# Another order of the work inside a batch of the mixer: expert work in the last third, projections in other slots

## The diff under test

The expert work of the next batch took one slot per step in slots 4 to 20. It now takes every second slot from slot 41 on and ends in slot 9 of the following batch (12 steps in the last third, 5 in the first). The first batch alone does its expert work at slots 0 to 16. The slot and gate tables and the row table are now set in two places, and the batch before the last has a body of its own. The chunks of the projections and of the convolution lie in other slots, some two to a slot and some one in two slots, and the res projection of unit 0 is made one batch ahead. The last unit's output y is written over its gate buffer `res[1]`, and no longer over the first half of `x1`. `add_out` comes one slot later, and the last step that forms y of unit 0 comes two slots later. From slot 34 on the state buffers are taken two further in the turn, so that 64 slots of six buffers close on each other. The activation steps (SILU) and the step that adds to delta lie in other slots.

```diff
     TH = T // 2
     NS, NX, NY, NK, NRES = 6, 3, 2, 4, 4
     LEAD = NS + 1
-    FFN = 4
-    BACK = FFN + SL
+    SKIP = 34
+    FFN, FIRST_FFN = 41, 0
+    FILL, READ, PICK = FFN, FFN + 7, FFN - 2
+    SET = 34
+    EARLY = (J * N - READ + 1) // 2 - 1
+    BACK = 16
     ADD = BACK + NK
-    OUT = 6
-    GATE = 3
-    SILU = (8, 8, 7, 9)
-    STEP = 9
+    OUT = 7
+    GATE, COMBINE = 3, (5, 3, 3, 3)
+    SILU = {5: ((0,), 1), 25: ((), 2), 33: ((1,), None), 39: ((2,), 3), 54: ((3,), 4)}
+    STEP = {7: 1, 27: 2, 41: 3, 55: 4}
     SQUARE = 12
     SCALE = (ADD + TH, ADD + T)
-    TURN = {37: (0, 1, 2, 3), 41: (4, 5, 6, 7)}
-    TURNED = {42: (0, 1), 43: (2, 3), 46: (4, 5), 47: (6, 7)}
+    TURN = {33: (0, 1, 2, 3), 37: (4, 5, 6, 7)}
+    TURNED = {40: (0, 1), 41: (2, 3), 42: (4, 5), 43: (6, 7)}
...
     xc_now = [x1_half[1], xc[3][:], xc[2][:], xc[3][:]]
-    y_now = [xc[0][:], xc[1][:], xc[2][:], x1_half[0]]
+    y_now = [xc[0][:], xc[1][:], xc[2][:], res[1][:]]
 
     plan = {}
-    for start, branch, ahead, unit in ((0, "conv", 0, 1), (4, "res", 0, 0), (10, "ssm", 0, 2), (16, "conv", 0, 2),
-                                       (20, "res", 0, 1), (25, "ssm", 0, 3), (29, "res", 0, 2), (33, "conv", 0, 3),
-                                       (39, "res", 0, 3), (49, "ssm", 1, 0), (53, "conv", 1, 0), (57, "ssm", 1, 1)):
-        for c in range(C):
-            plan[start + c] = (branch, ahead, unit, c)
+    for branch, ahead, unit, slots in (
+            ("conv", 0, 1, (0, 1, 2, 3)),
+            ("ssm", 0, 2, (10, 12, 14, 16)),
+            ("conv", 0, 2, (18, 20, 22, 24)),
+            ("ssm", 0, 3, (25, 25, 26, 27)),
+            ("res", 0, 1, (27, 28, 28, 29)),
+            ("res", 0, 2, (29, 30, 32, 32)),
+            ("conv", 0, 3, (33, 34, 35, 36)),
+            ("res", 0, 3, (37, 38, 39, 39)),
+            ("ssm", 1, 0, (45, 46, 47, 48)),
+            ("conv", 1, 0, (49, 50, 51, 52)),
+            ("ssm", 1, 1, (53, 54, 55, 56)),
+            ("res", 1, 0, (57, 58, 59, 60)),):
+        for c, start in enumerate(slots):
+            plan.setdefault(start, []).append((branch, ahead, unit, c))
...
     def pair_landed(b, p):
 
-        i = p % (NS // 2)
-        full = len([v for v in range(J * N // 2) if v % (NS // 2) == i])
-        return pair_added[i], 16 * (b * full + p // (NS // 2) + 1)
+        i = held(2 * p) // 2
+        uses = [v for v in range(J * N // 2) if held(2 * v) // 2 == i]
+        return pair_added[i], 16 * (b * len(uses) + uses.index(p) + 1)
+
+    def held(q):
+
+        return (q + (2 if q >= SKIP else 0)) % NS
+
+    def held_before(q):
+
+        return max(v for v in range(-J * N, q) if held(v % (J * N)) == held(q))
 
     def batches(eng, body):
 
-        body(0, True, False)
-        with eng.Fori(1, NB - 1) as b:
-            body(b, False, False)
-        body(NB - 1, False, True)
+        body(0, True, True, False)
+        with eng.Fori(1, NB - 2) as b:
+            body(b, False, True, False)
+        body(NB - 2, False, False, False)
+        body(NB - 1, False, False, True)
+
+    def at_slot(v, start, end, first, more, last):
+
+        if first and 0 <= v - FIRST_FFN < end:
+            return 1, v - FIRST_FFN
+        if not last and not first and v + J * N >= start and (v + J * N - start) % 2 == 0 and (v + J * N - start) // 2 < end:
+            return 1, (v + J * N - start) // 2
+        if more and start <= v < J * N and (v - start) % 2 == 0 and (v - start) // 2 < end:
+            return 2, (v - start) // 2
+        return None
...
-        def body(b, first, last):
-            if not last:
+        def body(b, first, more, last):
+            if first:
                 for i in range(NK):
                     sp.wait_ge(back_in[i], (b + 1) * 16 * (T // NK))
                     sp.sem_inc(g.passed_sp, 1)
                 load_expert(b + 1, 0)
                 load_expert(b + 1, 1)
-            for s in range(SL):
-                if not last:
-                    store_slots(b + 1, s)
-                if not first and s >= 4 and s % 2 == 0:
-                    store_result(b - 1, s // 2 - 2)
-            if not first:
-                store_result(b - 1, G2 - 2)
             if not last:
                 sp.wait_ge(x1_turned, (b + 1) * G2)
                 sp.sem_inc(g.passed_sp, 1)
-                sp.wait_ge(out_done, count(b * G2))
-                sp.sem_inc(g.passed_sp, 1)
                 load_x(b + 1, 0)
+            for s in range(SL):
+                if not last and (first or s >= EARLY):
+                    store_slots(b + 1, s)
+                if not first and s >= SL - G2 + 2:
+                    store_result(b - 1, s - SL + G2 - 2)
+            if not first:
+                store_result(b - 1, G2 - 2)
             if not first:
                 store_result(b - 1, G2 - 1)
             if not last:
@@ -828,7 +857,16 @@
                 sp.sem_inc(g.passed_sp, 1)
                 load_x(b + 1, 1)
                 store_x1(b + 1)
+            if more:
+                load_expert(b + 2, 0)
+                load_expert(b + 2, 1)
             load_resids(b)
+            if more:
+                for i in range(NK):
+                    sp.wait_ge(back_in[i], (b + 2) * 16 * (T // NK))
+                    sp.sem_inc(g.passed_sp, 1)
+                for s in range(EARLY):
+                    store_slots(b + 2, s)
...
+                if not first or q >= PICK:
+                    item = at_slot(q, PICK, SL, False, more, last)
+                    if item:
+                        pick(b + item[0], item[1])
+                for v in (q, q + 1):
...
-        def set_now(nb):
-            for i in range(NK):
-
-                dve.wait_ge(back_in[i], nb * 16 * (T // NK))
+        def set_slots(nb):
+            for i in range(NX):
+
+                dve.wait_ge(picked_in[i], nb * 16 * len(range(i, SL, NX)))
             nc.vector.tensor_copy(slot_now[:], g.slot_token[:, bass.ds(nb, 1), :].rearrange("p a s -> p (a s)")).then_inc(now_set, 1)
             dve.wait_ge(routed_scaled, nb * SL)
             nc.vector.tensor_copy(gate_now[:], g.slot_gate[:, bass.ds(nb, 1), :].rearrange("p a s -> p (a s)")).then_inc(now_set, 1)
-            nc.vector.tensor_copy(row_now[:], g.token_row[:, bass.ds(nb, 1), :].rearrange("p a s -> p (a s)")).then_inc(now_set, 1)
+
+        def set_rows(nb):
+            for i in range(NK):
+
+                dve.wait_ge(back_in[i], nb * 16 * (T // NK))
+            nc.vector.tensor_copy(row_now[:], g.token_row[:, bass.ds(nb, 1), :].rearrange("p a s -> p (a s)")).then_inc(rows_set, 1)
...
             if q == GATE:
                 gate(b, J - 1)
+            if q == COMBINE[J - 1]:
                 combine(b, J - 1)
             if q in range(OUT, OUT + T, 2):
                 add_out(b, (q - OUT) // 2, last)
...
+                    if more and q == SET:
+                        set_slots(b + 2)
...
-                    if n == SILU[j]:
-                        gate_res(b, j)
-                    if not (last and j == J - 1):
-                        nb, nj = (b, j + 1) if j < J - 1 else (b + 1, 0)
-                        if n == SILU[j]:
-                            activate(nb, nj)
-                        if n == SILU[j] + 1:
-                            soft_exp(nb, nj)
-                        if n == SILU[j] + 2:
-                            soft_log(nb, nj)
-                        if n == SQUARE:
-                            square(nb, nj)
-                    if n == SILU[j]:
+                    gates, unit = SILU.get(q, ((), None))
+                    for gated_unit in gates:
+                        gate_res(b, gated_unit)
+                    if unit and not (last and unit == J):
+                        activate(b + unit // J, unit % J)
+                    if q in SILU:
                         both_tables()
+                    for step, at in ((soft_exp, 1), (soft_log, 2)):
+                        unit = SILU.get(q - at, ((), None))[1]
+                        if unit and not (last and unit == J):
+                            step(b + unit // J, unit % J)
+                    if n == SQUARE and not (last and j == J - 1):
+                        square(*((b, j + 1) if j < J - 1 else (b + 1, 0)))
...
-        def fill(b, v, last):
-            if not last and FFN <= v <= FFN + SL:
-                fill_bank(b + 1, v - FFN)
-
-        def body(b, first, last):
-
-            for v in range(FFN, NS):
-                fill(b, v, last)
+        def fill_first(v):
+            if FIRST_FFN <= v <= FIRST_FFN + SL:
+                fill_bank(1, v - FIRST_FFN)
+
+        def body(b, first, more, last):
+
             for j in range(J):
                 for n in range(1, N, 2):
                     q = j * N + n
@@ -1285,16 +1341,22 @@
                         if n == 1:
 
                             pe.wait_ge(gated, count((b * J + j - 1) * C + c + 1))
```

(106 more changed lines are left out.)

6 lines of the change are left out of this document (3 added, 3 removed).

## What the kernel has to compute

```python
# mixer: inner = 512 channels, 16 states per channel
xr = x @ W_in.T
x_ssm, res = xr[..., :inner], xr[..., inner:]
x_conv = silu(causal_conv4(x_ssm) + conv_b)
delta = softplus(x_conv)
A_d = exp(delta[..., None] * -exp(A_log))
Bx = x_conv * x_conv
h_t = A_d_t * h_(t-1) + Bx_t[..., None]      # scan over 2048 tokens
y_t = x_conv_t * sum(h_t, axis=-1)
y = y * silu(res) + D * x_conv
return y @ W_out.T
# experts: each of 8 experts picks 256 tokens of a batch
routed = x[b_idx, routed_indices]            # gather
outputs = einsum('ebmd,edf->ebmf', routed, experts) * gate_values
routed_back = zeros_like(x).at[b_idx, routed_indices].set(outputs)
```

## Where the time went without the edit

| What | Value |
|---|---|
| median of three runs | 4163.42 us |
| the profiled execution, time / span | 4216.15 us / 4214.4 us |
| VectorE busy, whole span | 3288.8 us (78%) |
| TensorE busy, whole span | 2922.9 us (69%) |
| ScalarE busy, whole span | 1962.2 us (47%) |
| 1500 to 1860 us, inside the mixer: TensorE, VectorE, ScalarE busy | 297.11, 321.32, 217.26 of 360 us |
| the same, TensorE's granted clock | 0.92 of full |
| expert matmul of the mixer, 7 batches (L1201) | 115.9 us |
| output projection, 8 batches (L1260) | 197.4 us |

### Its profile

The page is one execution under the profiler, slowest core; times in us unless marked ns, Lnnn a source line. Parts: engine busy times, 40 slices in busy tenths (PEclk is TensorE's granted clock), DMA queues, the critical chain, the costliest instruction groups (busy, mean ns, idle before and its releaser), DMA issues. The chain is left out here.

```text
span 4214.4 us, 30011 instructions
## 1 busy us (share of the span) xinstructions
PE 2922.9 (69%) x8800; PEld 1673.3 (40%) x8800; DVE 3288.8 (78%) x2882; ACT 1962.2 (47%) x1946; POOL 1202.6 (29%) x816
## 2 busy tenths in 40 slices
PE   7600488788789779878978987887897686005553
PEld 7600243345336335433533633443352376004332
DVE  4699279987997997898799799889899745993222
ACT  4300276665555665566655657556566244001111
POOL 0000246134313614513351361342001000005665
PEclk9655799899899899989989998998999755557776
DMA  5200467667657676666775766766566453005666
GB/s 217 118 3 0 125 144 165 135 146 179 154 122 179 145 153 158 165 142 127 182 161 121 174 156 139 158 166 147 107 150 138 98 201 133 3 0 174 208 205 231
DMA packets 155160, 592.70 MB, mean 141 GB/s; under 512 B 23072, under 2 KB 74800, under 8 KB 107952
## 3 DMA queue, kind: packets, MB, share of 16 engines
q0 software_dynamic: 66048, 369.15, 41.2%
q1 hardware_dynamic: 89008, 222.40, 14.6%
HBM read 171.50 MB, written 117.46 MB: 69 GB/s over the span
## 5 line engine op out<-in xcount | busy, mean ns | idle before, releaser
L985 DVE TENSOR_TENSOR_SCAN state<-state,drive 128x2048 f32<-128x2048 f32 x512 | 2233.0, 4405 | 130.9 <-ACT state L1129 130.8
L1129 ACT ACTIVATE state<-delta,neg_a 128x2048 f32<-128x2048 f32 x512 | 1024.9, 2003 | 693.1 <-PE ps_states L1288 460.9
L1288 PE MATMUL ps_states<-state,ident 128*128 128x512 f32 x2048 | 1072.0, 672 | 375.5 <-DMA state<-state 322.8
L1288 PEld LDWEIGHTS ps_states<-state,ident 128*128 128x128 f32 x2048 | 430.3, 216 | 957.6 <-issue 539.0
L885 POOL DMA_DIRECT2D state<-state x256 | 234.7, 917 | 1733.0 <-DVE state L985 1654.7
L1228 PE MATMUL ps_proj<-x1t,w_in 128*128 128x512 f32 x1024 | 487.6, 614 | 54.7 <-ACT res L1073 23.8
L1244 PE MATMUL ps_proj<-conv_in,tap 128*128 128x512 f32 x1024 | 465.3, 604 | 33.3 <-ACT delta L1066 33.3
L867 POOL DMA_INDIRECT back<-routed_rows,row_now x128 | 406.3, 3175 | 96.7 <-issue 35.1
L855 POOL DMA_INDIRECT picked<-normed_rows,slot_now x128 | 287.8, 2249 | 244.4 <-DVE row_now L914 187.8
L1228 PEld LDWEIGHTS ps_proj<-x1t,w_in 128*128 128x128 f32 x1024 | 195.2, 195 | 300.4 <-issue 220.3
L1244 PEld LDWEIGHTS ps_proj<-conv_in,tap 128*128 128x128 f32 x1024 | 195.3, 194 | 280.6 <-issue 280.6
(11 more groups left out here) (229 smaller groups left out, 3202.2 us busy)
## 6 DMA issues: line engine op xcount, KB each, us to landing
state<-state POOLq DMA_DIRECT2D x256, 1024.0 KB, 7.2
delta<-xc POOLq DMA_DIRECT2D x24, 1024.0 KB, 11.9
rows_in<-in_x SPq DMA_DIRECT2D x8, 2048.0 KB, 12.0
normed_rows<-rows_in SPq DMA_DIRECT2D x8, 2048.0 KB, 6.9
expert<-in_experts SPq DMA_DIRECT2D x64, 256.0 KB
routed_rows<-routed SPq DMA_DIRECT2D x128, 128.0 KB
x<-in_x SPq DMA_DIRECT2D x16, 1024.0 KB, 5.3
x_rows<-x SPq DMA_DIRECT2D x16, 1024.0 KB, 4.5
```

The costliest lines, as they stand in the source:

```text
L985: nc.vector.tensor_tensor_scan(state[q % NS][:], state[q % NS][:], drive[j % 2][:], 0.0, ALU.mult, ALU.add).then_inc(state_ready, 1)
L1129: nc.scalar.activation(state[q % NS][:], delta[j % 2][:], ACT.Exp, scale=g.neg_a[:, j, n:n + 1]).then_inc(decay_ready, 1)
L1288: mm = nc.tensor.matmul(ps_sum[c][:], g.ident[:], state[q % NS][:, c * CH:(c + 1) * CH], start=(n == 1), stop=(n == N - 1))
```

## A guess before measuring

The prediction took VectorE to bound the mixer, with gains only from its idle time. Waits of 154 us going, less 18 us for a fuller last third, gave 136 us off 4163: about 4030 us, from 3960 to 4125.

## On the chip

Run time went down by 4.0%.

The changed kernel took 4022.28 us (median of four, 4011.93 to 4030.71), the kernel before in its four runs 4173.16 us. The ratio is 0.9601, with a 95% interval of [0.9537, 0.9665]: about 151 us or 4.0% faster. The predicted time was 4030 us.

What follows compares the result with a forecast made beforehand.

Steps and rivals of the forecast that it cites:

- VectorE sets the pace, and the gain can only come out of its gaps: In the mixer VectorE is busy 321.32 of 360 us; only its idle 38.7 us per 360 us can be gained.
- The waits of the residual add and of the output step go nearly whole: Over six full batches, 128 us ahead of the add and 26 us ahead of the output step nearly vanish.
- The expert steps are what held them up: In a batch's first third TensorE does expert steps beside output projection; moving 12 of 17 out shortens the waits.
- The scans' 77 us of waits stay: VectorE's waits ahead of scans, 77.2 us between 800 and 3400 us, were kept as they are.
- The expert steps in the last third cost 3 us per batch: Expert steps added to TensorE's already full last third of a batch cost about 3 us per batch, 18 in all.
- the pairs called overbooked: In the last third, convolution pairs of slots need 10.6 us of TensorE against 8.7 us for two scans.
- The sum: Over the whole kernel, 154 - 18 = 136 us gained, taking 4163 us to about 4030 us.
- The way to slower: Each of 12 moved steps makes TensorE wait for ScalarE, 5 us passed on: 4295 us; slower by over 2% 0.07.

## Afterwards

### Why the prediction was right, and which of its steps was not

The change made the kernel 4.0% faster (4173.16 to 4022.28 us, ratio 0.9601), and the prediction said 4030 us. **The main cause is TensorE's work in slots 4 to 20 of a batch.** There TensorE was busy for 100.73 of 103.83 us at full clock, so it and not VectorE set the pace. The change took expert steps and projection chunks out, TensorE's work fell to 74.75 us, below VectorE's 75.94 us, and these slots now take 79.36 us. As means of six batches, slots 4 to 20 took 104.2 us before and 79.1 us with the change. With the expert steps one per slot again and most projection chunks of the first third back, and all else left as changed, they took 97.7 us: 18.6 of the 25.1 us per batch came back.

The second cause is the turn of the state buffers, which shortened the seam of two batches (slots 0 to 4) from 31.6 to 23.7 us; its measurements follow below. The mixer's scans took 2777.9 us from first to last before, 2616.6 us with the change, and 2774.7 us in the kernel with expert steps and projections put back. That 158.1 of the 161.3 us came back so is partly chance: 7.2 us per batch of it lie at the seam, where TensorE was now busy for all of 31.13 us, while before it was busy for 25.29 of 32.03 us.

- **VectorE sets the pace, and the gain can only come out of its gaps.** Right as a bound: its busy time hardly moved (3288.8 to 3285.3 us), and its idle time per 360 us in the mixer fell from 38.7 to 11.8 us. But the share over the mixer hid nearly a third of a batch with another limit. The Trainium skill, "Perfetto Trace Analysis", section "Optimization Strategy", says that a kernel can have regimes whose most-contended engine changes, and that interleaving them may help. By that page the trace agrees: 97% busy TensorE in slots 4 to 20, and VectorE busy for 219.0 of the 220.7 us of slots 20 to 64.
- **The waits of the residual add and of the output step go nearly whole (154 us).** Right: up to the last scan they went from 131.8 and 26.4 us to 2.6 us and none.
- **The expert steps are what held them up.** Half of it. With the expert steps alone one per slot again the scans' stretch grew by 74.5 us, with the projection chunks alone back by 46.3 us, and the prediction did not speak of the projection chunks that left the first third. The kernel before shows the share of the expert steps by itself: its last batch has none, and slots 4 to 20 took 85.9 us in it against 104.2. Its first batch has expert steps but no output projection, and took 85.8 us: it is the sum that was too much.
- **The scans' 77 us of waits stay.** This step failed. They fell to 34.8 us, although the prediction had the 7.03 us wait at the seam among its rows. With 64 slots on six buffers, the first four slots of a batch took buffers used only four slots before, and not six (the short turn). The change moves that short turn to slot 34. With the old turn put back alone the seam took 32.0 us in place of 23.7, slots 34 to 42 took 44.5 in place of 48.6, and the whole stretch grew by 38 us. Put alone into the kernel before, the new turn gained only 8.9 us: there the short turn cost 7.2 us at its new place.
- **The expert steps in the last third cost 3 us per batch.** No such cost was seen. Slots 42 to 64 went from 103.9 to 101.5 us (part of the normalising left them), and with the expert steps of slots 41 to 57 taken out again they took 101.4 us. So the pairs called overbooked, 10.6 us of TensorE in 8.7, had room around them. A loss of about 35 us did come, at another instruction and for other reasons: the gate step waits longer for the state sums, on average 1.5 us at slot 3, 2.7 at slot 19 and 1.6 at slot 51. With the expert steps one per slot again these waits stayed (33.3 against 35.9 us up to the last scan). The later add and output step, put alone into the kernel before, brought the one at slot 19 (2.7 us), with the projection chunks and their activation steps back the one at slot 51 was gone, and with the old turn of the buffers the one at slot 3.
- **The sum.** 136 us were forecast, 154 less 18. From 800 us to the last scan the waits of adds, output step and scans fell by 129 + 26 + 42 us and those of the gate step grew by 35, which makes about 162 us; the stretch fell by 161.3. An unforeseen gain of 42 us and an unforeseen loss of 35, where 18 was set for a cost that did not show, left the sum near the result. So the time was hit partly by two errors of opposite sign.
- **The way to slower** (TensorE's waits for ScalarE in front of the moved steps, 5 us each). The waits came, but small: TensorE's idle time ahead of the expert matmuls grew from 6.4 to 32.1 us in the whole kernel, and slots 42 to 64 did not grow.

What stays open: the short turn costs 7.2 us at slot 34 in the old order of work and 4.1 us in the new one, and no run took apart which neighbouring work makes the difference. Of the 25.1 us of slots 4 to 20, 6.5 did not come back; in the kernel with both put back TensorE's work there was 92.23 us in one batch and not 100.73, since it had 47 expert matmuls for 60 and 20 of the input projection for 32, and VectorE's was 76.70 us and not 78.53, but no run put exactly this work back. The output in `res[1]`, the later add within the new order and the places of the activation steps were not tried by themselves in the changed kernel either.

### What to carry to other kernels

Cut a repeated unit of work at its slots and compare the engines' busy time stretch by stretch: an engine at 83% over the unit can be at 97% in a quarter of its slots, and moving work out of there pays until the next engine is the limit. The instruction that shows the wait tells little about the cause; here, reading one slot later moved the wait from the adds (131.8 to 57.0 us) to the scans (77.2 to 129.7 us) and gained 4.9 us per batch. When the number of slots is no multiple of the number of buffers, look for the short turn and try it at another place: here it cost 8.3 us per batch at the seam and 4.1 us at slot 34 of the new order, but 7.2 us there in the old one.

### What the hardware showed that was not expected

- Two costs in TensorE's order added more than in proportion: the expert steps one per slot cost 12.4 us per batch alone, the projection chunks put back 6.3 us, and both 24.7 us. Most of the excess lies at the seam, 1.1 and 1.0 us alone and 7.2 us together, where with both TensorE was busy for all of 31.13 us in one batch.
- TensorE's matmuls follow at the same steps in both kernels (3.43 and 3.44 us from the start of a sum to what follows it), so a turn of TensorE for a pair of slots can be added up from its rows. One of the kernel before, with the pair's sum, two expert steps, two convolution chunks and a piece of the output projection, comes to 3.43 + 2 x 1.08 + 6.88 + 3.65 = 16.1 us, as measured from sum to sum.
- A scan of 2048 elements takes 4.40 us, 2.15 ns each, while the output step over as many elements takes 2.35 us. The Trainium skill, "DVE: opcode table, instruction layouts, handler registers and perf-mode slots", section "Datapath and trigger behaviour", says that the scan's program runs at half throughput. By that page the trace nearly agrees: the ratio here is 1.87. The 64 scans of a batch take VectorE 277 us (4.33 us from start to start), and of the changed kernel's 330.5 us about 11 us are gaps (11.8 of 360 us).
